# A four-layer graph network: one-hots of the step list from an HBM table in the convolution and attention layers

### What does this kernel compute?

```python
# L0: the summing layer
out = jax.ops.segment_sum(jnp.take(x, src, axis=0), dst, num_segments=x.shape[0])
# L1: two relational convolutions
m = jax.nn.relu(h[src] + xe)
sums = jax.ops.segment_sum(m, etype * n + dst, num_segments=R * n)
...
# L2: the graph convolution
xw = x @ W
norm = (dis[src] * dis[dst])[:, None]
agg = jax.ops.segment_sum(xw[src] * norm, dst, num_segments=N) + b
# L3: attention, twice
alpha = jnp.einsum('ehc,ehc->eh', q[dst], k[src]) / jnp.sqrt(jnp.float32(ch))
alpha = _segment_softmax(alpha, dst, n)
msg = v[src] * alpha[:, :, None]
out = jax.ops.segment_sum(msg, dst, num_segments=n).reshape(n, heads * ch)
return out + x @ ws + bs
```

### What was edited?

In the summing layer the one-hots are made as before, and each half of them (128 x 1024 floats, 512 KB) is stored in a table in HBM, `one_hots`. In "gcn", "att0" and "att1" VectorE makes none; the SP queue loads each half from the table into the same ring of two halves, in one DMA, once `step_done` says that the half two before has been used up. TensorE waits for the load (`hots_in`) in place of `hot_made`. In the summing layer `hot` also waits until the store of the half two before has ended.

```diff
+        hot_tab = nc.dram_tensor("one_hots", (HALVES_A, P, H8 * P), F32).ap()
...
+            def store_hots():
+                def half(h, i, par):
+                    sp.wait_ge(ev("sum.hot_made"), at("sum.hot_made", H4 * h + H4))
+                    sp.dma_start(hot_tab[bass.ds(h, 1)].rearrange("a p f -> p (a f)"),
+                                 ring_oh[:, par * H8:par * H8 + H8, :].rearrange("p s f -> p (s f)")).then_inc(hots_out[par], 16)
+                halves(sp, HALVES_A, half)
+
+            def load_hots(ph):
+                def half(h, i, par):
+                    sp.wait_ge(ev(ph + ".step_done"), at(ph + ".step_done", H8 * h + H8))
+                    sp.dma_start(ring_oh[:, par * H8:par * H8 + H8, :].rearrange("p s f -> p (s f)"),
+                                 hot_tab[bass.ds(h, 1)].rearrange("a p f -> p (a f)")).then_inc(hots_in[par], 16)
+                halves(sp, HALVES_A, half)
+                if ph in ATTS:
+                    sp.wait_ge(ev(ph + ".step_done"), at(ph + ".step_done", H8 * HALVES_A + H8))
+                    sp.dma_start(ring_oh[:, 0:H8, :].rearrange("p s f -> p (s f)"), hot_tab[0]).then_inc(hots_in[0], 16)
...
             store_table("sum", H[:, :, :], h_tab, "ln0.ready")
+            store_hots()
...
             store_table("gcn", y2, h_tab, "gcn.table_made")
+            for par in range(2):
+                sp.wait_ge(hots_out[par], 16 * (HALVES_A // 2))
+            load_hots("gcn")
...
                 store_table(ph, kvt, kv_tab, ph + ".table_made")
+                load_hots(ph)
...
-                    pe.wait_ge(ev(ph + ".hot_made"), at(ph + ".hot_made", H4 * h + g + 1))
+                    if ph == "sum":
+                        pe.wait_ge(ev(ph + ".hot_made"), at(ph + ".hot_made", H4 * h + g + 1))
+                    else:
+                        pe.wait_ge(hots_in[par], hots_seen(ph, i + 1, par))
...
-                def transpose_hots(h, par, j):
-
-                    pe.wait_ge(ev(ph + ".hot_made"), at(ph + ".hot_made", H4 * h + 2 * j + 2))
+                def transpose_hots(i, par, j):
+
+                    pe.wait_ge(hots_in[par], hots_seen(ph, i + 1, par))
...
-                    transpose_hots(h + 1, 1 - par, 0)
+                    transpose_hots(i + par, 1 - par, 0)
                     blks = registers(pe, blkA, h + 1, NB, H4)
                     pick_queries(h + 1, 0, blks)
-                    transpose_hots(h + 1, 1 - par, 1)
+                    transpose_hots(i + par, 1 - par, 1)
...
-            def hot(ph, h, par, g):
+            def hot(ph, h, i, par, g):
 
                 dve.wait_ge(ev(ph + ".step_done"), at(ph + ".step_done", H8 * h + 2 * g + 2))
+                dve.wait_ge(hots_out[par], 16 * i)
...
-                woven(ph, acc, blkA, NB, width, H4, lambda h, i, par, g: hot(ph, h, par, g))
+                woven(ph, acc, blkA, NB, width, H4, lambda h, i, par, g: hot(ph, h, i, par, g) if ph == "sum" else None)
...
-                        hot(ph, h + 1, 1 - par, 0)
                         sums = add_part(h - 2, par, 0, old, sums)
-                        hot(ph, h + 1, 1 - par, 1)
...
-                        hot(ph, h + 1, 1 - par, 2)
...
-                        hot(ph, h + 1, 1 - par, 3)
```

More of the change, by code:

```diff
@@ L187, in total @@
             if event == "hot_made":
-                return hv * H8 if stage in RELS else (hv + (stage in ATTS)) * H4
+                return hv * H8 if stage in RELS else hv * H4 * (stage == "sum")
             if event == "step_done":
@@ L265, in gnn_kernel @@
         gath = [ev(f"gathered{k}") for k in range(16)]
+        hots_in = [ev(f"hots_in{k}") for k in range(2)]
+        hots_out = [ev(f"hots_out{k}") for k in range(2)]
         xe_in = [ev(f"edge_rows_in{k}") for k in range(16)]
@@ L273, in gathers_seen, with hots_seen @@
             return 16 * (rounds_before(ph, par) + i)
+        def hots_seen(ph, i, par):
+            loads = {"gcn": 0, "att0": HALVES_A // 2, "att1": HALVES_A // 2 * 2 + 1 - par}[ph]
+            return 16 * (loads + i)
         def edge_rows_seen(ph, i, par):
@@ L951, in _ @@
             plain_phase("sum", arena, A0)
+            for par in range(2):
+                dve.wait_ge(hots_out[par], 16 * (HALVES_A // 2))
             v.tensor_tensor(X[:, :, :], X[:, :, :], acc0[:, :, 0:D], ALU.add).then_inc(dve_done, own.up())
@@ L1226, in half @@
                     if early == 0:
-                        for k in range(H4):
-                            hot(ph, h + 1, 1 - par, k)
                         for n in range(3):
@@ L1277, in _ @@
                 PER = SECOND + (2 * H4 if nh > 1 else H4)
-                for k in range(H4):
-                    hot(ph, 0, 0, k)
                 skewed(dve, half)
```

### What does the profiler show before the change?

One profiled execution on the slowest core, in us unless ns is written; L12 is line 12 of the kernel. 1 busy time (PEld: TensorE's weight loads), 2 busy tenths in 40 slices (PEclk: granted clock), 3 DMA queues, 4 the chain that ended last, 5 costly groups with the idle time before them and its releaser, 6 DMA issues.

```text
span 4502.6 us, 73107 instructions
## 1 busy us (share of the span) xinstructions
PE 3067.1 (68%) x12255; PEld 2075.0 (46%) x12256; DVE 2921.8 (65%) x8899; ACT 982.5 (22%) x3628; POOL 2834.8 (63%) x2906
## 2 busy tenths in 40 slices
PE   5888866777785577777636666537667765766675
PEld 5777753333335233333524444316555553555553
DVE  5222237777778677777862222268888886888787
ACT  0000002222223222222310000014444442222222
POOL 3777776777771577777017777716666652666664
PEclk7555556666659666666855555568988887888888
DMA  2221114333340333333112112113333322333332
GB/s 68 52 52 52 52 40 112 104 105 104 105 92 0 100 105 104 104 104 104 6 28 52 52 52 53 49 52 88 90 89 91 90 76 72 89 88 89 87 89 75
DMA packets 288760, 339.79 MB, mean 75 GB/s; under 512 B 63778, under 2 KB 226780, under 8 KB 288732
## 3 DMA queue, kind: packets, MB, share of 16 engines
q0 software_dynamic: 107520, 250.80, 20.6%
q1 hardware_dynamic: 181212, 88.70, 6.9%
HBM read 324.53 MB, written 14.71 MB: 75 GB/s over the span
## 4 chain that ended last, share of the span: by engine, by line
POOL 32%; issue 22%; PE 15%; DVE 13%; DMA 11%; ACT 4%; DVEq 2%; POOLq 1%; ACTq 0%; SPq 0%
POOL rings L403 32%; DMA rings<-h_table,idx 7%; PE bank L636 5%; DMA rings<-kv_table,idx 3%; PE bank L735 3%; ACT arena L530 2%; DVE Y L994 1%; PE bank L677 1%; PE bank L651 1%; DVE arena L1153 1%; PE bank L579 1%; DVE arena L903 1%; PE bank L705 1%; DVE rings L1116 1%; PE bank L698 1%
## 5 line engine op out<-in xcount | busy, mean ns | idle before, releaser
L403 POOL DMA_INDIRECT rings<-h_table,idx x1968 | 1865.3, 948 | 903.6 <-issue 802.4
L403 POOL DMA_INDIRECT rings<-kv_table,idx x928 | 930.6, 1003 | 614.6 <-issue 348.2
L636 PE MATMUL bank<-rings 128*128 128x256 f32 x2080 | 1022.6, 613 | 361.5 <-ACT rings L456 202.4
L903 DVE TENSOR_TENSOR arena<-bank,arena 128x256 f32 (+2 forms) x1504 | 577.2, 384 | 986.5 <-PE bank L579 437.3
L579 PE MATMUL bank<-rings 128*128 128x128 f32 x1856 | 722.8, 494 | 319.7 <-DMA rings<-h_table,idx 267.0
L636 PEld LDWEIGHTS bank<-rings 128*128 128x128 f32 x2080 | 469.2, 274 | 913.9 <-DVE arena L903 702.6
L579 PEld LDWEIGHTS bank<-rings 128*128 128x128 f32 x1856 | 468.0, 313 | 517.4 <-DMA rings<-h_table,idx 376.3
L456 ACT ACTIVATE rings<-rings 128x128 f32<-128x128 f32 x1040 | 321.1, 309 | 823.4 <-DVE rings L976 816.1
L976 DVE TENSOR_TENSOR rings<-rings 128x128 f32<-128x128 f32 x1040 | 306.4, 295 | 216.7 <-DMA rings<-h_table,idx 206.3
L705 PE MATMUL bank<-arena,rings 128*128 x1888 | 308.0, 313 | 151.6 <-ACT rings L517 151.6
L735 PE MATMUL bank<-arena,rings 128*128 128x137 f32 (+1 forms) x1856 | 318.6, 339 | 115.5 <-DVE arena L1153 63.4
(11 more groups left out here) (186 smaller groups left out, 2919.0 us busy)
## 6 DMA issues: line engine op xcount, KB each, us to landing
rings<-in_edge_attr SPq DMA_DIRECT2D x1040, 64.0 KB, 1.9
rings<-h_table,idx POOLq DMA_INDIRECT x1968
rings<-kv_table,idx POOLq DMA_INDIRECT x928
kv_table<-arena SPq DMA_DIRECT2D x2, 3200.0 KB, 11.1
h_table<-H SPq DMA_DIRECT2D x3, 1600.0 KB, 7.3
h_table<-arena SPq DMA_DIRECT2D x1, 1600.0 KB, 7.1
out<-X SPq DMA_DIRECT2D x1, 1536.0 KB, 6.9
wrel<-in_L_gnn_weight SPq DMA_DIRECT2D x2, 512.0 KB, 5.5
```

The source lines that it names most:

```text
L403: nc.gpsimd.indirect_dma_start(out=ring[:, s, :], out_offset=None, in_=table, in_offset=bass.IndirectOffsetOnAxis(ap=idx[:, par, k:k + 1], ...
L636: nc.tensor.matmul(bank[k][:, 0:SEG], ring_xe[:, s, :], ring_oh2[:, s, :], start=True, stop=True)\
L903: v.tensor_tensor(a, bank[(per * par + k) % 8][:, 0:width], a, ALU.add).then_inc(ev(ph + ".added"), 1)
```

### What were the times without the change?

| what | value |
|---|---|
| time, median of 3 | 4516.75 us (4502.63 to 4522.36) |
| span of the profiled execution | 4502.6 us (its own time 4502.63 us) |
| busy: PE, DVE, POOL, ACT | 68%, 65%, 63%, 22% |
| one-hots of this step list (L913, DVE) | 936 of two each, 395.1 us, 424 ns each |
| gathers (L403, POOL), both tables | 2896, 1865.3 + 930.6 us |
| shares of the chain that ended last | POOL 32%, issue 22%, PE 15%, DVE 13%, DMA 11%, ACT 4% |
| moved by DMA | 339.79 MB, mean 75 GB/s |

### Did it help?

The edit cost 6.4% of the run time.

The changed kernel takes 4803.48 us (median of four executions; 4787.05 to 4811.79) against 4514.22 us before (now the median of four; 4502.63 to 4522.36): a ratio of 1.0638, with a 95% interval of 1.061 to 1.0667. The forecast was 4800 us. The profiled execution of after has a span of 4799.7 us.

The account below looks back on a forecast made before the run. The attention layers decide, each half's chain waiting for the table load: 255 us over 116 halves plus 30 us of lost clock, on 4514.22 us before, gave a forecast of 4800 us, range 4660 to 4970 us.

Parts of the forecast that it names:

- Nothing gained or lost in the summing layer and the graph convolution: In sum and gcn, GpSimd's nearly unbroken gathers make a half last about 10 us, hiding store and load: no gain.
- The delay of a half: In att0 and att1, a load of 3.8 us less 1.6 us adds 2.2 us per half, 255 us over 116 halves.
- The load's size: Loading 512 KB in the attention layers, interpolated between 64 and 1600 KB: 3.5 us, about 3.8 us beside the gathers.
- The work that follows on TensorE up to the maxima's transposes: In an attention half, transposes, picked queries, transposes again and the maxima's transposes follow in order within 3.0 us.
- The lost clock: A TensorE that idles more may lose granted clock, then 0.88 and 0.87 in the attention layers: say 30 us.
- The same 2.2 us for both attention layers: Each half of att0 and att1, 11.7 us long in both, was to grow by about 2.2 us.
- VectorE's relief: In the attention layers, 1.7 us less VectorE work per half cannot shorten a chain that waits for the load.
- The other side of the forecast: Gathers' loop holds attention halves, load lands in slack: 0.8 us a half saved, 90 us, about 4425 us; chance faster 0.06.

### Why was the prediction right?

The main cause of the slowdown: with a ring of two halves, the load of the next half's one-hots cannot start before the weighted sums of the half before have ended, and then it takes 3.6 us. TensorE is idle for 2.8 to 3.0 us of that in a mean half of the two attention layers, 357.6 us in all. The load became a link of each half's chain (26.1% of it in the first attention layer). With the same loads allowed to start two halves earlier, through a ring of four halves, the kernel took 4482.1 us against 4803.48 us, and TensorE's wait for the table fell from 357.6 to 28.1 us.

- Nothing gained or lost in the summing layer and the graph convolution, because GpSimd's gathers set the pace there: right. The graph convolution's VectorE time fell from 150.86 to 67.16 us in a window of 580 us and the gathers in it stayed 464; the two layers took 649.6 and 675.5 us against 649.1 and 675.1 us.
- The delay of a half, load (3.8 us forecast) less the 1.6 us that TensorE needed before its transposes anyway, 2.2 us: right in the half that was read, where the transposes started 3.75 us after the sums' end in place of 1.6 us. Over all halves the mean delay is 2.56 us in the first attention layer (4.04 against 1.48 us) and 1.58 us in the second (3.82 against 2.24 us), about 240 us together against the 255 us forecast. The load's size, interpolated from transfers of 64 and 1600 KB, was right as well: 3.6 us over the page, 3.8 us in the first attention layer. The Trainium skill ("DMA: Bandwidth & Descriptors", Anatomy of one DMA — SWDGE (gpsimd) path) gives about 2.0 us fixed plus bytes at 436 GB/s for a DMA issued by GpSimd; for 512 KB that is an estimate of 3.2 us, and the trace has 3.6 us for one issued by SP beside gathers.
- The work that follows on TensorE up to the maxima's transposes (transposes, the picking of the queries, transposes again) was taken to keep its 3.0 us: too short, and read in an untypical half. Before the change this stretch took 3.88 us on average in the first attention layer, because the maxima's transposes often waited for VectorE (43.3 us in 58 halves); after it, without that wait, it took 4.47 us, because the work itself ran slower: the first eight picks in it took 2.01 us on average where they had taken 1.17 us, at a mean granted clock of 0.73 in place of 0.88. In the second layer it took 4.15 us against 4.09 us. So a wait for VectorE did go, and the slower work took more than that gave.
- The lost clock, put at 30 us: mis-sized. The granted clock fell from 0.88 to 0.73 in the first attention layer and from 0.87 to 0.79 in the second. With ten unread transposes on TensorE ahead of the wait, which brought the first back to 0.83, the kernel took 4747.84 us, a ratio to the kernel before of 1.0537 in place of 1.0638: at least some 46 us were the clock, in place of 30. The load came as late as before in that run; the stretch from the transposes to the maxima's transposes fell from 4.47 to 3.49 us in the first layer. The Trainium skill ("TensorE: Matmul & The Clock Gate", HAM oscillation) describes such a loop, in which DMA waits send the clock back down and the work after them runs slower; this trace agrees, with 0.73 against 0.88, and here waits of 2.8 to 3.0 us, shorter than those in the page's example, were enough.
- The same 2.2 us for both attention layers: wrong in the split, near in the sum. The first grew by 184.8 us (3.2 us a half), the second by 105.9 us (1.8 us a half); together 291 us, forecast 285 us. In the second layer the chain before the change ran over gathers to a larger part (GpSimd's issues 24.0% and the gathers' landing 12.1%, against 16.3% and 9.4% in the first), and TensorE waited 62.3 us there, against 25.7 us, for VectorE's reductions, which follow the gathers, just before the transposes. So its transposes had started 2.24 us after the sums and not 1.6 us, part of the wait for the load replaced one that had been there, and its clock fell less. That reading is from the traces; no run separated the two.
- VectorE's relief shortens nothing: right in the time of the change as made. Of the 116 x 1.7 = 197 us of one-hot instructions, only some 26 us came back even where the load was off the chain (the ring of four, a ratio of 0.9942). The other side of the forecast, 4425 us, asked for 90 us and is out of reach of that run too.
- That the traffic would not cost by itself was assumed, not argued. It holds: with the attention layers' loads sent to memory that nothing reads, and VectorE making their one-hots, the kernel took 4511.0 us, a ratio of 1.0001 (0.9982 to 1.002), at 132 GB/s in place of 88. And with each load cut in two, the first piece issued when half of the weighted sums were done, it took 4493.7 us: a ratio of 0.9967 with the same bytes.

### What carries over to other kernels?

Replacing on-chip work by a load moves the question from its busy time to its start: an engine can refill a buffer piece by piece as it comes free, while one DMA waits for the last reader and then adds its whole time to landing. Before trading, find in the trace the time from the last read of the old contents to the first use of the new ones, and compare it with the transfer's time to landing (1.6 against 3.6 us here). If it is shorter, give the buffer another turn or cut the load along the reader's progress; then look at what else sets the pace, since the freed engine may have been nearly idle in the chain (197 us of instructions taken off VectorE were worth 26 us).

### What did the runs show of the hardware?

- 44 to 46 GB/s more DMA traffic beside indirect gathers (132 and 133 against 88 and 87 GB/s, DMA engines 44% busy against 30%) left the gathers as they were: a median of 949 ns each against 946 ns before, and no change in the kernel's time (0.9982 to 1.002).
- A wait of TensorE costs twice here. With an idle stretch of 2.8 to 3.0 us added to a mean half, the mean granted clock fell from 0.88 to 0.73 in the first attention layer (halves of 14.9 us) and from 0.87 to 0.79 in the second (13.7 us); the first eight picks then mostly took 1.79 to 2.07 us in place of 1.15 us. With the waits gone (the ring of four) it was 0.86 and 0.85. Ten transposes of 1.31 us in all, put into the wait, made the kernel faster (a ratio of 1.0537 in place of 1.0638) though nothing reads their result.
